# Two conv blocks' taps of the first token half placed ahead of the dt chain on VectorE

**Profiler page.** How to read it: one execution, slowest core, us unless ns; L and a number is a source line. 1 busy time by engine, 2 the same in 40 slices (tenths; PEclk the granted TensorE clock), 3 DMA queues, 4 the chain that set the end, 5 groups by cost and what they waited for, 6 DMA issues and landing times.

```text
span 140.2 us, 1711 instructions; the slowest of 8 cores (134.0 to 140.2 us)
## 1 busy us (share of the span) xinstructions
PE 108.8 (78%) x558; PEld 70.7 (50%) x558; DVE 96.3 (69%) x205; ACT 63.4 (45%) x124; POOL 37.9 (27%) x53
## 2 busy tenths in 40 slices
PE   0666497369995997459999999898999895997900
PEld 0132375248994785247544424263464773776800
DVE  0402999999394662975498298968975479899740
ACT  3237689355911176705787921405034544382000
POOL 1200102530064231004103340230633023389320
PEclk9999999968999599955999999999999998699755
DMA  3989972000000000000000000000000000000022
GB/s 101 218 180 294 358 229 85 0 7 0 2 0 0 5 0 0 0 0 0 0 0 0 0 0 0 5 0 0 2 0 0 0 5 2 0 0 2 12 68 82
DMA packets 3580, 5.80 MB, mean 41 GB/s; under 512 B 1264, under 2 KB 2672, under 8 KB 3440
## 3 DMA queue, kind: packets, MB, share of 16 engines
q1 hardware_dynamic: 3280, 5.59, 13.8%
q10 hardware_dynamic: 288, 0.07, 0.2%
HBM read 5.13 MB, written 0.52 MB: 40 GB/s over the span
## 4 chain that ended last, share of the span: by engine, by line
PE 47%; DVE 29%; DMA 8%; issue 5%; ACT 5%; POOL 2%; SPq 1%; POOLq 0%; DVEq 0%; ACTq 0%
DMA x<-in_u 8%; DVE glo L632 5%; PE ps_p L991 4%; PE ps_c L1171 4%; DVE ghi L630 4%; PE ps_a L1066 3%; PE ps_p L1140 3%; PE ps_q L1147 3%; PE ps_q L1066 3%; PE ps_p L1080 3%; PE ps_a L1080 2%; PE ps_a L951 2%; DVE xn L617 2%; PE ps_a L953 2%; PE ps_q L991 2%
## 5 line engine op out<-in xcount | busy, mean ns | idle before, releaser
L951 PE MATMUL ps_a<-xhi,w_fc_tern 128*128 128x256 f16 x64 | 16.9, 300 | 4.1 <-DVE w_fc_tern L677 2.4
L281 POOL TENSOR_TENSOR gsq<-gsq 128x512 f32<-128x512 f32 x9 | 12.4, 1383 | 17.2 <-ACT gsq L386 16.9
L380 ACT ACTIVATE g<-ps_a,fc_s 128x512 f32<-128x512 f32 x16 | 11.0, 685 | 13.4 <-PE ps_a L953 11.2
L953 PE MATMUL ps_a<-xlo,w_fc_tern 128*128 128x256 f16 x64 | 16.9, 299 | 0.0
L632 DVE SCALAR_TENSOR_TENSOR glo<-g,fc_s,ghi 128x512 f16<-128x512 f32 x16 | 14.9, 930 | 0.6
L630 DVE TENSOR_SCALAR ghi<-g,fc_s 128x512 f16<-128x512 f32 x16 | 11.5, 720 | 2.5 <-ACT g L380 2.5
L601 DVE BATCH_NORM_STATS2 xstat<-x 128x6 f32<-128x256 f32 x12 | 4.5, 418 | 10.4 <-DMA x<-in_u 10.3
L991 PE MATMUL ps_p<-w_center,ghi 128*128 128x257 f16 x32 | 9.0, 310 | 3.3 <-DVE w_center L714 3.3
L951 PEld LDWEIGHTS ps_a<-xhi,w_fc_tern 128*128 128x128 f16 x64 | 7.0, 109 | 7.5 <-DVE xlo L624 4.3
L272 POOL TENSOR_TENSOR xrstd<-xvar,neg_half 128x2 f32<-128x2 f32 x6 | 4.6, 762 | 21.5 <-DVE xvar L609 21.5
L386 ACT ACTIVATE gsq<-g 128x512 f32<-128x512 f32 x16 | 9.8, 628 | 0.1
(11 more groups left out here) (172 smaller groups left out, 244.1 us busy)
## 6 DMA issues: line engine op xcount, KB each, us to landing
w_in_raw<-in_w_in SPq DMA_DIRECT2D x1, 1344.0 KB, 15.8
w_fc_raw<-in_w_fc SPq DMA_DIRECT2D x2, 512.0 KB, 6.7
w_proj_raw<-in_w_proj SPq DMA_DIRECT2D x2, 512.0 KB, 12.2
x<-in_u SPq DMA_DIRECT2D x2, 256.0 KB, 7.2
w_out_sb<-in_w_out SPq DMA_DIRECT2D x1, 512.0 KB, 6.6
out<-x SPq DMA_DIRECT2D x4, 128.0 KB, 2.7
spread_sb<-in_spread SPq DMA_DIRECT2D x1, 256.0 KB, 10.9
keep_sb<-in_chunk_keep SPq DMA_DIRECT2D x1, 128.0 KB, 11.8
```

What stands on the lines that cost most here:

```text
L281: nc.gpsimd.tensor_tensor(acc, acc, gsq[:, r % 2, j, :], ALU.add).then_inc(s_acc, 1)
L380: nc.scalar.activation(g[:, i % 3, :], ps_a[i % 2][:, :], ACT.Gelu, scale=fc_scale).then_inc(s_gelu, 1)
L951: nc.tensor.matmul(ps_a[i % 2][:, b * HALF:(b + 1) * HALF], w_fc_tern[:, k, cols], xhi[STAGE[u]][:, k, tok], start=(k == 0), stop=False)
L953: last = nc.tensor.matmul(ps_a[i % 2][:, b * HALF:(b + 1) * HALF], w_fc_tern[:, k, cols], xlo[STAGE[u]][:, k, tok], start=False, stop=(k = ...
```

**Starting point.**

- time, median of three runs: 142.48 us (140.76 to 143.61)
- the profiled execution, its own time: 141.97 us
- its span on the slowest core (core 3): 140.2 us
- spans of the eight cores: 134.0 to 140.2 us
- granted TensorE clock, mean, by core: 0.907 to 0.957

**Computes.**

```python
x = x + 0.5 * ffn(layernorm(x))
x = x + mamba(layernorm(x))          # the change is in here
x = x + 0.5 * ffn(layernorm(x))

# mamba, cut
zxbcdt = u @ in_proj_w.T
z, xBC, dt_raw = split(zxbcdt)       # 512, 768 (six blocks of 128 channels), 64
conv = causal depthwise convolution of xBC over the tokens, four taps
xBC = silu(conv + conv_b);  x, B, C = split(xBC)
dt = softplus(dt_raw + dt_bias);  A = -exp(A_log)
y = chunked_scan(xh, dt, A, B, C) + xh * D
yg = y * silu(z)
return (yg * rsqrt(mean(yg * yg) + EPS) * norm_weight) @ out_proj_w.T
```

**Patch.** VectorE's taps of blocks 3 and 4, first half, are issued before the dt chain and no longer behind it. The taps of block 0, second half, take the place behind the chain, ahead of the wait for the exponentials, where they stood behind it. The order of the tap groups among themselves (`DVE_TAPS`) stays.

```diff
@@ -745,6 +745,8 @@
             taps(0, 0)
             taps(2, 0)
+            taps(3, 0)
+            taps(4, 0)
             dve.wait_ge(s_dte, 1)
             nc.vector.tensor_scalar(dt_one[:, :], dt_exp[:, :], 1.0, None, ALU.add).then_inc(s_one, 1)
@@ -769,8 +771,7 @@
                                     mid[:, :].unsqueeze(2).to_broadcast([P, CPH, Q]), ALU.subtract).then_inc(s_dtc, 1)
 
-            taps(3, 0)
-            taps(4, 0)
+            taps(0, 1)
             dve.wait_ge(s_exps, 3)
             nc.vector.tensor_tensor(shrink_dt[:, :], shrink[:, :], dt[:, :], ALU.mult).then_inc(s_sdt, 1)
@@ -778,7 +779,6 @@
             dve.wait_ge(s_low, 1)
             nc.vector.tensor_scalar(beyond[:, :], low[:, :], -LIMIT, None, ALU.is_lt).then_inc(s_low, 1)
-            taps(0, 1)
             taps(5, 0)
             taps(2, 1)
```

**Estimate beforehand.** The order in which PSUM banks come free bounds the kernel; 3.57 us of idle and 2.9 us of low clock give about 6.5 us, taken as 6.0: 142.5 - 6.0 = 136.5 us, range 134.0 to 139.6.

**After the run.** New time over old: 0.950, so faster.

The changed kernel took 134.61 us (median of four runs, 133.38 to 135.19); the kernel before, beside it, 141.91 us (median of four, 140.76 to 143.61). The ratio is 0.950 with a 95% interval of 0.938 to 0.962: faster, by about 7.3 us. The profiled execution took 134.09 us, with a span of 132.2 us on its slowest core, core 0.

The account below looks back on a forecast made before the run.

Parts of the forecast that it names:

- What bounds the stage: TensorE may overwrite the fourth xBC block's PSUM bank only after VectorE's three first-half taps, behind the dt chain; 3.57 us idle.
- The low clock is a consequence of the idle time: After TensorE's idle, granted clock 0.50 from 61.0 to 64.5 us; eight matmuls take 3.78 instead of 1.89, the next 2.90.
- About 6.5 us earlier at the gate products: On TensorE's path, 3.57 us of idle go, and another 2.9 us if the clock stays at 2.4 GHz.
- The dt chain half a microsecond late and hidden: On VectorE, the dt chain starts about 0.5 us late, hidden because TensorE needs no exponentials before two gate products, near 64.8.
- I take 6.0 us off, as two waits are now tight: Takes 6.0 us off the whole time, to 136.5 us, as two waits on VectorE and ScalarE are now tight.

**Why the prediction was right, and where its terms were mis-sized.**

The forecast was 136.5 us, faster; the kernel took 134.61 us. The main cause is that TensorE's 3.57 us wait for a PSUM bank is gone, and with it the half-speed clock that followed. With that wait put back into the changed kernel, and VectorE's order left as changed, it took 142.35 us against 143.15 for the kernel before. With the wait filled by matmuls that nobody reads, and nothing else changed, the clock stayed full and the kernel before took 138.89 us.

- **What bounds the stage** (a bank that VectorE frees only behind the dt chain): right. Moving only the six taps of blocks 3 and 4 gave 0.945 of the time of the kernel before; moving only the three taps of block 0, second half, gave 1.003.
- **The low clock is a consequence of the idle time**: right. With 14 unread matmuls in the wait, the granted clock stayed at 1.00, the 2.4 GHz level, where it had been 0.50, the 1.2 GHz level. The Trainium skill, page "TensorE: Matmul & The Clock Gate", section "What's actually happening", says that the default is the throttled clock and that activity releases it; by that rule the filled wait keeps the clock up, and the trace agrees (1.00 against 0.50).
- **The sum, 3.57 us of wait and 2.9 us of clock, "About 6.5 us earlier at the gate products"**: right, 6.59 us on the slowest cores; up to the first scan matmul the stretch is 6.13 us shorter on the mean of eight. From the start of one product to the start of the next, the wait gave 3.74 us (5.46 to 1.72) and the two products behind it 2.85 us (6.31 to 3.46). But 2.9 us is not what the clock is worth alone. Filling the wait, which restores the clock and leaves the wait, shortened the stretch from 21.36 to 19.63 us, 1.73 us on the mean and 2.2 on the slowest core. The other 4.4 us (19.63 to 15.23) go with VectorE's taps: 3.75 us until the bank of block 3 is free, and 0.66 us in the two products behind it, which at full clock run into the taps of block 4. The prediction counted those 0.66 us, which the slow clock hides, as clock.
- **The dt chain half a microsecond late and hidden**: right. Measured from the start of the second-half products of blocks 1 and 2, the chain began 0.30 us later (0.76 against 0.46 us). The decay transposes began at 63.84 us on the slowest core, and the last of what they need from VectorE was done at 61.27.
- **"I take 6.0 us off, as two waits are now tight"**: the step that missed, by a little: the time fell by 7.3 us. No such wait held TensorE up, and the stretch took its 6.13 us on the mean in full. Had the three taps of block 0 stayed behind the exponentials, one would have: then the second gate product waits 0.59 us or more and the stretch is 0.92 us longer.
- **Not in the forecast**: what follows the first scan matmul was put at nothing, and it is a further 1.26 us shorter on the mean of the cores, 1.02 on the slowest (62.76 to 61.74). The timelines of TensorE at the very end show one place, first the slowest core of the kernel before, then that of the changed one:

```profile
131.73 0.42 PE L991 MATMUL ps_q<-w_center,glo 128*128 128x257 f16 x1
131.94 0.42 PE L991 MATMUL ps_q<-w_center,ghi 128*128 128x257 f16 x1
```

```profile
124.69 0.27 PE L991 MATMUL ps_q<-w_center,glo 128*128 128x257 f16 x1
124.81 0.28 PE L991 MATMUL ps_q<-w_center,ghi 128*128 128x257 f16 x1
```

  The last eight matmuls ran at the low clock before and at the full clock after, 0.21 against 0.11 us apart. A second place is the last feed-forward part, where TensorE waits 2.0 us for VectorE in every kernel. The windows of the 4 us behind that wait, first core 3 and then core 4 of the kernel before:

```profile
117.36:121.36 4.00, 4.00 (x21) 2.92 (x22) 3.73 (x5) 1.11 (x2) 1.26 (x1) 0.57 0.01 2
114.22:118.22 4.00, 3.47 (x30) 2.89 (x31) 3.73 (x5) 1.96 (x4) 1.27 (x1) 1.00 0.01 2
```

  The same wait was followed by the low clock on one core and not on the other. Over all kernels the length of this last stretch goes with the number of cores on which the clock was low in these two places (granted clock 0.66 or less over the 4 us behind the wait, 0.71 or less over the last eight matmuls):

| kernel | last stretch, mean | low behind the 2.0 us wait | low in the last matmuls |
|---|---|---|---|
| only the taps of blocks 3 and 4 moved | 60.86 | 1 of 8 cores | 0 of 8 |
| kernel before, its wait filled | 61.02 | 1 | 0 |
| changed | 61.16 | 5 | 0 |
| changed, TensorE's wait put back | 61.63 | 5 | 2 |
| before | 62.42 | 6 | 7 |
| only the taps of block 0 moved | 62.64 | 7 | 7 |

  The change does not touch these stages, so most of this gain goes with the clock there. No run changed that clock alone, and why it falls on fewer cores is not shown.

**What to carry to other kernels.**

When an engine waits for a buffer, look at what its reader does before it gets there: work in the reader's own idle time, ahead of a chain that waits on a third engine, cost the chain 0.3 us and saved 6 here. Price a TensorE wait with the clock that follows it. The two add up where the wait itself goes (6.59 us here, 6.5 forecast); where only the clock is restored, expect less than its share (2.2 of 2.85 us here), as matmuls at half speed hide later waits that open once the clock is back. A move that only fills a reader's idle time is worth nothing while the same late producer stands behind its next wait; it may be worth something (0.9 us here) once that producer is on time.

**What the runs showed of the hardware.**

Fourteen fp16 matmuls of 128x512 into an unused bank, 3.19 us in a wait of 3.74 us issue to issue, kept the granted clock at 1.00 on all eight cores and brought the kernel before from 143.15 to 138.89 us with no other change. The spread between cores in the stretch from the second-half products to the first scan matmul, 20.86 to 21.83 us, fell to 0.02 us or less in that kernel and in the changed one: with the clock level, eight cores ran the same instructions in the same time. A 3.57 us wait was followed by the low clock on all eight cores of the kernel before; a 2.0 us wait later in the same execution was followed by it on six of them and not on the other two, so the length of that wait alone did not decide it.
